# Chunked attention's opening: order of the first copies, turns and products

**Trace summary.** How to read it: one execution, slowest core, us unless ns; L and a number is a source line. 1 busy time by engine, 2 the same in 40 slices (tenths; PEclk the granted TensorE clock), 3 DMA queues, 4 the chain that set the end, 5 groups by cost and what they waited for, 6 DMA issues and landing times. The chain is left out here.

```text
span 1934.9 us, 44403 instructions
## 1 busy us (share of the span) xinstructions
PE 1807.5 (93%) x17091; PEld 1540.5 (80%) x17091; DVE 1334.9 (69%) x3641; ACT 658.5 (34%) x1523; POOL 266.6 (14%) x200
## 2 busy tenths in 40 slices
PE   5999999789877999999999889988999999999998
PEld 4888788567666888988888777767888888888887
DVE  4656664467658888988988848855766666666664
ACT  2444443244353112202321236645333323233332
POOL 3222333301010000000000058811000000000000
PEclk9999999799878999999999989998999999999999
DMA  4000000222033000000000130001121111112101
GB/s 164 2 1 0 0 0 1 49 58 56 20 81 62 7 0 5 5 5 0 5 5 0 37 87 2 1 26 24 26 32 16 30 19 22 27 16 33 16 1 44
DMA packets 139265, 47.73 MB, mean 25 GB/s; under 512 B 108178, under 2 KB 138418, under 8 KB 139186
## 3 DMA queue, kind: packets, MB, share of 16 engines
q1 hardware_dynamic: 139186, 46.66, 10.6%
HBM read 42.43 MB, written 4.19 MB: 24 GB/s over the span
## 5 line engine op out<-in xcount | busy, mean ns | idle before, releaser
L2988 ACT ACTIVATE m_silu<-m_gate 128x512 f32<-128x512 f32 x136 | 81.4, 599 | 379.7 <-PE m_gate L630 379.7
L3069 DVE TENSOR_TENSOR m_act_up<-m_silu,m_up 128x512 f32<-128x512 f32 x136 | 93.5, 688 | 168.7 <-PE m_up L630 125.3
L3053 DVE SCALAR_TENSOR_TENSOR g_x<-m_y,m_combine,g_x 128x256 f32<-128x256 f32 x272 | 118.9, 479 | 52.1 <-PE m_y L630 50.5
L246 ACT ACTIVATE a_prob<-a_score,a_neg_max 128x128 f32<-128x128 f32 x256 | 90.4, 365 | 162.6 <-DVE a_neg_max L236 162.6
L630 PE MATMUL f_act<-f_hT_pair_high,f_kiT_high 128*128 128x256 f32 x448 | 127.5, 285 | 0.3
L2564 PE MATMUL f_out<-f_ko,f_gel 128*128 128x256 f32 x512 | 123.7, 390 | 2.1 <-issue 1.4
L630 PE MATMUL f_act<-f_hT_pair_low,f_kiT_high 128*128 128x256 f32 x448 | 124.4, 278 | 0.0
L630 PE MATMUL f_act<-f_hT_pair_high,f_kiT_low 128*128 128x256 f32 x448 | 123.8, 276 | 0.0
L2625 ACT ACTIVATE f_gel<-f_act 128x512 f32<-128x512 f32 x128 | 76.6, 598 | 122.9 <-PE f_act L630 102.4
L2564 PE MATMUL f_turn<-f_ko,f_gel 128*128 128x256 f32 x512 | 112.1, 379 | 0.0
L2564 PEld LDWEIGHTS f_turn<-f_ko,f_gel 128*128 128x128 f32 x512 | 97.2, 190 | 13.2
(11 more groups left out here) (439 smaller groups left out, 5201.6 us busy)
## 6 DMA issues: line engine op xcount, KB each, us to landing
f_gel<-in_L_ffn_key_in SPq DMA_DIRECT2D x16, 256.0 KB, 4.5
f_ko<-in_L_ffn_key_out SPq DMA_DIRECT2D x2, 2048.0 KB, 19.3
g_shared<-in_ctx SPq DMA_DIRECT2D x8, 256.0 KB, 2.7
fp_wq_nat<-in_L_ffn_w_q SPq DMA_DIRECT2D x8, 256.0 KB, 3.1
h_kept<-fp_hT SPq DMA_DIRECT2D x8, 256.0 KB, 2.6
g_shared<-h_kept SPq DMA_DIRECT2D x8, 256.0 KB, 3.0
g_ctx_next<-in_ctx SPq DMA_DIRECT2D x8, 256.0 KB, 2.6
g_ctx_all<-in_ctx SPq DMA_DIRECT2D x1, 2048.0 KB, 9.9
```

Source lines behind the costliest of these rows:

```text
L246: last = act.activation(self.prob[:, u % 4, j, :], self.score_bank[u % 2][:, j // 2, (j % 2) * P:(j % 2 + 1) * P], ACT.Exp, bias=self.neg_ ...
L2988: act.activation(silu[:, m, :], gate_bank[m][:, :], ACT.Silu).then_inc(silu_ready[m].sem, 1)
L3053: last = dve.scalar_tensor_tensor(x[:, tile, :], y_bank[n][:, t * D:(t + 1) * D], weight, x[:, tile, :], ALU.mult, ALU.add)
L3069: dve.tensor_tensor(act_up[:, m, :], silu[:, m, :], up_bank[m][:, :], ALU.mult) \
```

**Timings so far.**

| what | value |
| --- | --- |
| time, median of 3 runs | 1931.3 us (1929.0 to 1939.09) |
| the profiled execution's own time | 1936.66 us |
| its span in the profile | 1934.9 us |
| TensorE matmul busy (PE) | 1807.5 us, 93% |
| VectorE busy (DVE) | 1334.9 us, 69% |
| ScalarE busy (ACT) | 658.5 us, 34% |
| GpSimd busy (POOL) | 266.6 us, 14% |
| mean granted TensorE clock | 0.969 |
| the chunked stage begins | 369.3 us from the span's start |

**Computes.**

```python
def _L0_xattn_ref(query, key, value, in_proj_w, in_proj_b, out_proj_w, out_proj_b, chunk_size):
    ...
    q = query @ wq.T + bq
    k = key @ wk.T + bk
    v = value @ wv.T + bv
    def to_blocks(x):
        return x.reshape(b, n, chunk_size, h, hd)
    qh, kh, vh = (to_blocks(q), to_blocks(k), to_blocks(v))
    scores = jnp.einsum('bnqhd,bnkhd->bnhqk', qh, kh) / np.sqrt(hd)
    attn = jax.nn.softmax(scores, axis=-1)
    out = jnp.einsum('bnhqk,bnkhd->bnqhd', attn, vh).reshape(b, seq, e)
    return out @ out_proj_w.T + out_proj_b
...
    x = x + _L0_attn_ref(_layernorm(x, axis=-1), ...)
    x = x + _L0_xattn_ref(_layernorm(x, axis=-1), ctx_1024, ctx_1024, ..., 64)
```

**Modification.** GpSimd copies the couples right after the first root, and clears the value and ones tiles behind the second root. The weights are turned in the two output banks instead of the ring. TensorE turns context pair 0 first of all, before it waits for the weights; it waits for the couples only at the two jobs that read them; it turns normalised pair 0 behind the weights, and normalised pair 1 ahead of the first scores. The first two uses of ring bank 1 trade their contents. ScalarE's order follows, and VectorE prepares the biases ahead of applying the first normalisation and applies the second one ahead of the first shift.

```diff
--- before.py
+++ after.py
@@ -939,7 +939,7 @@
         out = [s.ps(f"out{n}", [P, 512]) for n in range(2)]
         ln = LayerNorm(s, x)
         ring = TurnRing(s, (("keys", 0, 1), ("queries", 1, 1), ("xn", 1, 2), ("values", 0, 1), ("ctx", 1, 2)), 2)
-        turner = Turner(s, ring.bank, ident)
+        turner = Turner(s, out, ident)
         turner.weight(w_nat[:, 0:6, :], wT, 6)
         for block in range(KD):
             turner.jobs.append(([w_couples[:, t, block * P:(block + 1) * P] for t in range(2)], wT[:, block, NO:NO + D]))
@@ -981,17 +981,17 @@
         def _(pool):
             ln.setup(pool)
             ln.root(pool, 0)
+            pool.wait_ge(loaded, N_LOADS * 16)
+            for t in range(2):
+                pool.tensor_copy(w_couples[:, t, :].rearrange("p (n a d) -> p n a d", n=COUPLES, a=2),
+                                 w_nat[:, 6 + t, :].rearrange("p (a n d) -> p n a d", a=2, n=COUPLES)).then_inc(coupled, 1)
+            ln.root(pool, 1)
             pool.memset(v[:, :, :, :, :], 0.0).then_inc(v_zeroed, 1)
             pool.memset(ones[:, :], 0.0).then_inc(ones_cut, 1)
             pool.wait_ge(ones_cut, 1)
             for a in range(2):
                 pool.memset(ones[CHUNK * a:CHUNK * (a + 1), HD * a:HD * (a + 1)], 1.0).then_inc(ones_set, 1)
                 pool.wait_ge(ones_set, a + 1)
-            pool.wait_ge(loaded, N_LOADS * 16)
-            for t in range(2):
-                pool.tensor_copy(w_couples[:, t, :].rearrange("p (n a d) -> p n a d", n=COUPLES, a=2),
-                                 w_nat[:, 6 + t, :].rearrange("p (a n d) -> p n a d", a=2, n=COUPLES)).then_inc(coupled, 1)
-            ln.root(pool, 1)
             for i, _ in pairs_by_two(pool):
                 pool.wait_ge(ln.xn_ready, i + 1)
                 pair = x[:, bass.ds(2 * i, 2), :]
@@ -1083,21 +1083,35 @@
                                      stop=(k == KD - 1), skip_group_check=True)
                 last.then_inc(projected.sem, 1)
 
+            def produce_first(name, what):
+
+                bank = ring.free(pe, -2, name)
+                if what == "xn":
+                    last = ln.transposed(pe, bank, ident, 0)
+                else:
+                    pe.wait_ge(ctx_loaded, 16)
+                    for b in range(2):
+                        for k in range(KD):
+                            last = pe.transpose(bank[:, k * 2 * P + b * P:k * 2 * P + (b + 1) * P],
+                                                ctx_sb[:, b, k * P:(k + 1) * P], ident[:, :])
+                last.then_inc(ring.filled(name), 1)
+
+            produce_first("xn", "ctx")
             pe.wait_ge(loaded, N_LOADS * 16)
-            pe.wait_ge(coupled, 2)
-            turner.on_pe(pe)
+            for n in range(len(turner.jobs)):
+                if n == len(turner.jobs) - KD:
+                    pe.wait_ge(coupled, 2)
+                turner.turn(pe, n)
+            produce_first("ctx", "xn")
             turner.wait_all(pe)
-            produce(-2, "xn")
-            produce(-2, "ctx")
+            produce(-1, "keys")
             ring.wait_emptied(pe, -2, "ctx")
-            produce(-1, "keys")
-            ring.wait_emptied(pe, -2, "xn")
             produce(-1, "queries")
+            produce(-1, "xn")
             ring.wait_emptied(pe, -1, "keys")
             ring.wait_emptied(pe, -1, "queries")
             for half in range(2):
                 scores(0, 0, half, first=True)
-            produce(-1, "xn")
             produce(-1, "values")
             produce(-1, "ctx")
             pe.wait_ge(ones_set, 2)
@@ -1160,14 +1174,18 @@
                     act.copy(probT[:, 4 * bank:4 * bank + 4, :].rearrange("p c q -> p (c q)"), turned_bank[bank][:, :]) \
                         .then_inc(copied.sem, 1)
 
+            def empty_first(name, dst):
+                bank = ring.arrived(act, -2, name)
+                act.copy(dst[:, :, :].rearrange("p k t -> p (k t)"), bank[:, :]).then_inc(ring.done(name), 1)
+
+            empty_first("xn", ctxT)
             turner.on_act(act)
-            empty(-2, "xn")
-            empty(-2, "ctx")
+            empty_first("ctx", xnT)
             act.wait_ge(biases_ready, 1)
             empty(-1, "keys")
             empty(-1, "queries")
+            empty(-1, "xn")
             exponentials(0, 0)
-            empty(-1, "xn")
             empty(-1, "ctx")
             for i, _ in pairs_by_two(act):
                 copy_turned(i, 0)
@@ -1221,18 +1239,19 @@
                 last.then_inc(ring.done("values"), 1)
 
             ln.statistics(dve, 0)
-            ln.apply(dve, 0)
             first_links.link(dve, dve.tensor_reduce(parity[:, :], head_mask[:, :].rearrange("p (r a) -> p a r", a=2),
                                                     AX.X, ALU.add))
             dve.wait_ge(loaded, N_LOADS * 16)
             dve.tensor_scalar(bq_scaled[:, :], bqk[:, 0, :], QK_SCALE, None, ALU.mult)
             dve.tensor_tensor(bk_masked[:, :, :], bqk[:, 1, :].unsqueeze(2).broadcast_to([P, KD, 2]),
                               parity[:, :].unsqueeze(1).broadcast_to([P, KD, 2]), ALU.mult).then_inc(biases_ready, 1)
+            ln.apply(dve, 0)
             turner.on_dve(dve)
             ln.statistics(dve, 1)
+            ring.wait_filled(dve, -2, "ctx")
+            ln.apply(dve, 1)
+            shift(0, 0)
             dve.wait_ge(v_zeroed, 1)
-            shift(0, 0)
-            ln.apply(dve, 1)
             empty_values(-1)
             for i, _ in pairs_by_two(dve):
                 ln.statistics(dve, i + 2)
```

**Predicted.** TensorE was taken to set the pace, with waits in the stage's opening. Savings of 6.6 us and 3.3 to 5.0 us made 10 to 11.6 us together; 1931.3 - 11.1 = 1920.2 us, range 1914 to 1927.

**After the run.** The edit saved 0.67% of the run time.

| | before | after |
| --- | --- | --- |
| time, median of 6 runs each | 1933.86 us (1929.0 to 1939.09) | 1922.43 us (1918.04 to 1927.99) |
| the profiled execution's own time | 1936.66 us | 1922.68 us |
| its span in the profile | 1934.9 us | 1921.0 us |
| mean granted TensorE clock | 0.969 | 0.974 |

The ratio of the times is 0.9933, with a 95% interval of 0.9917 to 0.9949: faster by 0.67%, which is 13.0 us of 1933.86 (9.9 to 16.1). The medians differ by 11.4 us.

A forecast was written before the change was run, and what follows sets the result against it.

The forecast's parts named there:

- First step: Stage's opening: context, weights and pair, 24 blocks, turned in 6.5 us; key product starts near 376, which saves 6.6 us.
- Second step: Opening, behind the first turns: keys, queries and their emptying keep their lengths.
- Third step: Ahead of the first scores: turning the second normalised pair there costs up to 1.1 us.
- Fourth step: Between first scores and first turn of probabilities: 9.8 us become 4.8 to 6.5 with the moved turn; 3.3 to 5.0 saved.
- could add about one: Opening: a TensorE clock that rises earlier in the now unbroken work could add about one us of gain.
- the gain survives to the end: Behind the opening: order is the old one, TensorE stays the limit, so the gain should last: 1931.3 - 11.1 us.
- The way to the other side: A later stretch: one further 48 us slice at clock 0.7 costs some 15 us, giving about 1935 us; slower had chance 0.04.

**Why the prediction came out.**

The main cause of the measured 13 us (ratio 0.9933, interval 0.9917 to 0.9949) is the stage's opening, which takes 16.0 us instead of 31.2, in two parts of unequal kind. TensorE is idle for 2.6 us instead of 11.5, since it no longer waits 4.5 us for GpSimd's copy, 3.4 us for the second normalised pair and less between the groups of turns. And its busy time falls from 19.8 to 13.5 us, because the granted clock is 0.89 in the mean instead of 0.62. With the clock held up in the old order by filler turns alone the opening took 25.5 us, so the clock by itself is worth 5.75 us there (6.9 without the delay that the fillers made); the step from 25.5 to 16.0 is the order's. With the second normalised pair turned behind the first scores again, as before, the opening took 21.5 us; with that pair alone moved ahead in the old order it took 26.5. The two parts take 5.9 and 2.9 us of the 8.9 us of idle time, and 3.8 and 1.8 of the 6.3 us of slower work.

- The time. 1920.2 us was forecast, 1914 to 1927; 1922.43 was measured. The forecast gain, 11.1 us, lies beside 11.4 by the medians and 13.0 (9.9 to 16.1) by the ratio. The kernel before itself had a median of 1933.86 us over six runs, 2.6 above the three runs that the forecast started from, and this alone is more than the 2.2 us by which the forecast time is low.
- First step: context, weights and pair turned in one run, 24 blocks in 6.5 us, the key product 6.6 us earlier. It came 7.7 us earlier, 5.6 us into the stage instead of 13.3. The mechanism was right. The 24 turns took 5.3 us, from 372.2 to 377.5, as the clock was low only for their middle part (0.51 from 372.5 to 376.0 us); the size was 1.1 us short.
- Second step: keys, queries and their emptying keep their lengths. This one failed. From the start of the key product to that of the query product it was 1.8 us instead of 3.6, since the clock had risen by then (1.00 from 376.0 us on). With the second pair alone moved ahead in the old order, the key product took 3.78 us as ever, and with the pair put back in the new order 1.97: the work ahead of it makes the difference. Fillers ahead of it in the old order shortened it to 1.99 us too, so it is the clock.
- Third step: turning the second pair ahead of the scores costs up to 1.1 us there. It cost 0.6, at the full clock.
- Fourth step: between the scores' end and the first turn of probabilities 3.7 to 5.4 us would remain of 9.8. 3.7 remained, the lower end: at the full clock values and context are over in time, and shift and exponentials set the end. With the second pair put back behind the scores, the wait was 3.34 us again, the clock 0.55 behind it, and the opening 21.5 us.
- The clock was entered as "could add about one". This is the term that was mis-sized: beyond the forecast's upper sum of 11.6 us the opening gained 1.1 us in the turns, 1.9 from the key product to the pair's turn and 0.5 in that turn, 3.5 us together, which are work at the full clock wholly or mostly; and the upper edge of the fourth step was clock too. The forecast itself took the values at the full clock for half as long; the same halving of the key product's 3.78 us would have given the 1.9. A forecast that removes two idle stretches has to ask which work behind each then runs at the other level.
- That the gain survives to the end held: the loop's pairs are 16.64 us apart in both kernels, and 737.05 and 735.61 us lie between the opening's end and a later stage's weight load. The loop was said to keep TensorE busy without gaps; it is busy for 15.71 of the first 16.64 us in both kernels, at a clock of 1.00.
- The way to the other side, a later stretch at a lower clock, did not come: of 40 slices of the span none had a lower clock than before, the one with the opening and a later one rose by a tenth (0.7 to 0.8, 0.8 to 0.9), and the mean went from 0.969 to 0.974.

The opening gained 15.2 us in the traces where the forecast summed to about 11, and the whole kernel's ratio, with its interval, holds both. That the point came out so near the medians is luck in part: the runs spread over 10 us, and the sum lacked some 4 us of what the traces show for the opening.

The Trainium skill, TensorE: Matmul & The Clock Gate, section "What's actually happening", says that "the default state is throttled, and activity releases the throttle", with 1.2 and 2.4 GHz as the two levels. The traces here agree: 0.50 behind the waits, 1.00 behind unbroken work, and 3.78 against 1.97 us for the same key product.

GpSimd's new order (copies of the couples first, clearing of the value and ones tiles behind) gives 1.6 us when it is put alone into the old kernel, because TensorE began there with a wait for the couples: the idle time falls by 1.6 us. Its loss costs 1.85 us in the new kernel, where TensorE hardly waits for them: there the clearing of a 128x1024 tile falls beside VectorE's normalising, which then takes 1.39 us instead of 0.87. Only 0.7 of the 1.85 us are idle time; the rest is work at the lower clock, which lasted 6.6 us there instead of 3.5, and no run shows that the order made it last. The second number comes from one profile.

**What to carry to other kernels.**

At the opening of a stage, price each wait of TensorE twice: the wait itself, and the work behind it that runs at 1.2 instead of 2.4 GHz; here 8.9 us were idle time and 6.3 us slower work. Start TensorE on whatever is already loaded, into banks that are not in use yet, and put operands that another engine must prepare behind work that needs none. A part that moves an opening by 5 us shows in the whole time only dimly when runs spread over 10 us; count it from the stage's own first instruction in the trace, and part idle from busy time: here products that no edit touched took up to 1 us more or less in one trace than in another, as the clock changed its level sooner or later.

**What the runs showed of the hardware.**

TensorE's clock did not fall at the barrier between the stages but some time behind it. Before the change it was 1.00 from 367 to 369 us, with TensorE idle nearly throughout, 0.62 over the next 2 us and 0.50 after them; after the change it was 1.00 up to the stage's start at 372.0 us and fell among the first turns. With 16 fillers at the start it was 1.00 during them and through the 2.5 us of idleness that followed, and 0.54 in the stretch behind. With 36 fillers back to back it was 0.70 on average during them and 1.00 for the whole rest of the opening, through waits of up to 1.41 us.

These lines are from before, the first beside GpSimd's clearing and the second with GpSimd idle:

```profile
371.47 1.39 DVE L165 TENSOR_SCALAR x_ln_xn<-g_x,x_ln_mv,x_ln_rstd 128x256 f32<-128x256 f32 x2 [0.89 <-POOL x_ln_rstd L158]
...
393.26 0.73 DVE L165 TENSOR_SCALAR x_ln_xn<-g_x,x_ln_mv,x_ln_rstd 128x256 f32<-128x256 f32 x2
```

VectorE's tensor_scalar on 128x256 f32 tiles, twice, took 0.73 us alone, 0.87 us beside GpSimd's copies, and 1.39 us beside its clearing of a 128x1024 tile, in the first stretch of before and in the kernel with GpSimd's old order alike; and where the new order moved the clearing beside the second pair's, that one took 1.32 us. Beside GpSimd's tensor_tensor on 128x512 it took 1.60 us, with the second pair alone moved ahead in the old order. The Trainium skill, SBUF — State Buffer, section "Who interferes with whom", says that tensor_scalar can enter a mode in which it contends with GpSimd for shared ports. The longer durations here agree with such contention; which mode the instructions ran in, no run here shows.
